# Heads of an attention kernel: the value product of the first four key blocks as three passes of upper and lower halves, with its weights evicted on ScalarE and a new order of a unit

## The diff under test

Key blocks 0 to 3 of the second half are multiplied in three passes of float32r halves instead of as float32; the diagonal blocks of both halves stay float32. All twelve transposed jobs are evicted by ScalarE: into the first half's weights, into the second half's upper weights (rounded to float32r) or into its diagonal weights. VectorE no longer copies; it subtracts the upper part from the bank for the four jobs that are split (4, 6, 8, 10), and a bank of these is free only after that. Upper and lower halves of the values' first four blocks are made once a unit, by ScalarE and VectorE. The lists of calls of all four engines and the order of the banks are new; the core of the diff follows.

```diff
-        wt = [sb("a_wt0", [P, QT // 2, CH]), sb("a_wt1", [P, QT, CH])]
+        wt0 = sb("a_wt0", [P, QT // 2, CH])
+        wt1_hi = sb("a_wt1_hi", [P, QT // 2, CH], F32R)
+        wt1_lo = sb("a_wt1_lo", [P, QT // 2, CH], F32R)
+        wt1_diag = sb("a_wt1_diag", [P, QT // 2, CH])
+        v_hi = sb("a_v_hi", [P, 2, QT // 2, DH], F32R)
+        v_lo = sb("a_v_lo", [P, 2, QT // 2, DH], F32R)
...
-        TR_ACT = [3, 6, 8, 10]
-        TR_DVE = [j for j in range(TJ[QT]) if j not in TR_ACT]
-
-        def wait_weights_t(eng, w, jobs):
-
-            wait(eng, wt_done, w.count(len(TR_DVE), sum(j < jobs for j in TR_DVE)))
-            wait(eng, wta_done, w.count(len(TR_ACT), sum(j < jobs for j in TR_ACT)))
+        SPLIT = [4, 6, 8, 10]
+
+        def wait_weights_t(pe, w, c):
+
+            jobs = TJ[4 * c + 4]
+            wait(pe, wt_done, w.count(TJ[QT], jobs))
+            wait(pe, wtlo_done, w.count(len(SPLIT), sum(j < jobs for j in SPLIT)))
...
-                    act.activation(wt[half][:, a:b, col:col + P], src, ACT.Copy).then_inc(wta_done, 1)
+                    if half == 0:
+                        dst = wt0[:, a:b, col:col + P]
+                    elif a == 0:
+                        dst = wt1_hi[:, :, col:col + P]
+                    else:
+                        dst = wt1_diag[:, a - 4:b - 4, col:col + P]
+                    act.activation(dst, src, ACT.Copy).then_inc(wt_done, 1)
+
+                def v_upper(d):
+                    w = u + d
+                    if not w.exists():
+                        return
+                    act.wait_ge(v_in[w.batch], 16 * (w.head() + 1))
+                    if (w + -2).exists():
+                        act.wait_ge(pv_done, (w + -2).count(2, 2))
+                    act.activation(v_hi[:, w.batch, :, :], v[:, w.batch, 0:QT // 2, :],
+                                   ACT.Copy).then_inc(vhi_done, 1)
...
-                sign(0, 3); total(0, 0); qk_upper(1, 0); qk_upper(1, 1); exp(0, 1); exp(0, 2); exp(0, 3)
-                sign(0, 4); total(0, 1); weights_qk_hi(1); sign(0, 5); total(0, 2); qk_upper(1, 2)
-                z_upper(-1, 1); exp(0, 4); exp(0, 5); sign(0, 6); total(0, 3); total(0, 4); weights_t(0, 3)
-                qk_upper(1, 3); sign(0, 7); sign(1, 0); exp(0, 6); weights_t(0, 6); total(0, 5)
-                next_bias(1); weights_o_hi(-1); exp(0, 7); total(0, 6); z_upper(0, 0); sign(1, 1)
-                sign(1, 2); exp(1, 0); weights_t(0, 8); total(0, 7); weights_t(0, 10)
+                qk_upper(1, 0); weights_t(-1, 11); total(0, 0); v_upper(0); qk_upper(1, 1); weights_t(0, 0)
+                sign(0, 4); exp(0, 1); exp(0, 2); exp(0, 3); total(0, 1); weights_qk_hi(1); total(0, 2)
+                sign(0, 5); weights_t(0, 1); exp(0, 4); total(0, 3); z_upper(-1, 1); qk_upper(1, 2)
+                qk_upper(1, 3); sign(0, 6); weights_t(0, 2); exp(0, 5); weights_t(0, 3); weights_t(0, 4)
+                next_bias(1); total(0, 4); sign(0, 7); weights_t(0, 5); sign(1, 0); weights_o_hi(-1)
+                exp(0, 6); weights_t(0, 6); total(0, 5); exp(0, 7); weights_t(0, 7); z_upper(0, 0)
+                total(0, 6); weights_t(0, 8); sign(1, 1); sign(1, 2); weights_t(0, 9); total(0, 7)
+                exp(1, 0); sign(1, 3); weights_t(0, 10)
...
+                def weights_lo(d, job):
+
+                    w = u + d
+                    if not w.exists():
+                        return
+                    col = tile_of(job) % 4 * P
+                    dve.wait_ge(wt_done, w.count(TJ[QT], job + 1))
+                    src = place(w, "tr", job)[:, :].rearrange("p (k n) -> p k n", n=P)
+                    dve.tensor_tensor(wt1_lo[:, :, col:col + P], src,
+                                      wt1_hi[:, :, col:col + P].bitcast(F32),
+                                      ALU.subtract).then_inc(wtlo_done, 1)
+
+                def v_lower(d):
+                    w = u + d
+                    if not w.exists():
+                        return
+                    dve.wait_ge(vhi_done, w.count(1, 1))
+                    dve.tensor_tensor(v_lo[:, w.batch, :, :], v[:, w.batch, 0:QT // 2, :],
+                                      v_hi[:, w.batch, :, :].bitcast(F32),
+                                      ALU.subtract).then_inc(vlo_done, 1)
...
-                weights_t(-1, 7); rotate(1, 0); negate(0, 0); z_lower(-1, 0); weights_t(-1, 9)
-                magnitudes(0, 1); rotate(1, 1); magnitudes(0, 2); weights_t(-1, 11); magnitudes(0, 3)
-                negate(0, 1); negate(0, 2); rotate(1, 2); negate(0, 3); reciprocals(-1); rotate(1, 3)
-                weights_t(0, 0); magnitudes(0, 4); magnitudes(0, 5); negate(0, 4); weights_t(0, 1)
-                negate(0, 5); z_lower(-1, 1); add_out(-1, 0); weights_t(0, 2); add_out(-1, 1)
-                magnitudes(0, 6); weights_t(0, 4); weights_t(0, 5); negate(0, 6); add_out(-1, 2)
-                magnitudes(0, 7); magnitudes(1, 0); negate(0, 7); add_out(-1, 3)
+                magnitudes(0, 0); negate(-1, 7); weights_lo(-1, 6); rotate(1, 0); z_lower(-1, 0)
+                negate(0, 0); weights_lo(-1, 8); magnitudes(0, 1); rotate(1, 1); magnitudes(0, 2)
+                magnitudes(0, 3); negate(0, 1); negate(0, 2); negate(0, 3); weights_lo(-1, 10); v_lower(0)
+                rotate(1, 2); reciprocals(-1); magnitudes(0, 4); negate(0, 4); rotate(1, 3)
+                magnitudes(0, 5); z_lower(-1, 1); negate(0, 5); add_out(-1, 0); add_out(-1, 1)
+                add_out(-1, 2); magnitudes(0, 6); weights_lo(0, 4); negate(0, 6); add_out(-1, 3)
+                magnitudes(0, 7)
...
-                    for k in range(4 * part, 4 * part + 4):
-                        a = max(k - 4 * c, 0) * P
-                        last = pe.matmul(bank[:, a:CH], v[:, w.batch, k, :], wt[c][:, k, a:CH],
-                                         start=(k == 0), stop=(k == 4 * c + 3))
+                    if part < c:
+                        pe.wait_ge(vlo_done, w.count(1, 1))
+                        for k in range(4):
+                            k_hi, k_lo = v_hi[:, w.batch, k, :], v_lo[:, w.batch, k, :]
+                            pe.matmul(bank[:, :], k_hi, wt1_hi[:, k, :], start=(k == 0), stop=False)
+                            pe.matmul(bank[:, :], k_hi, wt1_lo[:, k, :], start=False, stop=False)
+                            pe.matmul(bank[:, :], k_lo, wt1_hi[:, k, :], start=False, stop=False)
+                        return
+                    diagonal = (wt0, wt1_diag)[c]
+                    for k in range(4):
+                        last = pe.matmul(bank[:, k * P:CH], v[:, w.batch, 4 * c + k, :],
+                                         diagonal[:, k, k * P:CH], start=(c == 0 and k == 0), stop=(k == 3))
...
-                project(1, K0); value_product(-1, 0, 0); score(0, 1); score(0, 2); transposes(-1, 8)
-                transposes(-1, 9); project(1, Q0); transposes(-1, 10); transposes(-1, 11); score(0, 3)
-                project(1, K1); project(1, Q1); transposes(0, 0); score(0, 4); value_product(-1, 1, 0)
-                transposes(0, 1); score(0, 5); value_product(-1, 1, 1); output(-1, 0); transposes(0, 2)
-                score(0, 6); output(-1, 1); transposes(0, 3); score(0, 7); transposes(0, 4)
-                transposes(0, 5); output(-1, 2); score(1, 0); transposes(0, 6); transposes(0, 7)
-                output(-1, 3)
+                transposes(-1, 7); project(1, K0); value_product(-1, 0, 0); score(0, 1); score(0, 2)
+                transposes(-1, 8); transposes(-1, 9); project(1, Q0); transposes(-1, 10); transposes(-1, 11)
+                score(0, 3); project(1, K1); project(1, Q1); score(0, 4); transposes(0, 0); score(0, 5)
+                value_product(-1, 1, 0); transposes(0, 1); value_product(-1, 1, 1); score(0, 6)
+                transposes(0, 2); output(-1, 0); output(-1, 1); output(-1, 2); transposes(0, 3)
+                transposes(0, 4); score(0, 7); transposes(0, 5); output(-1, 3); score(1, 0)
+                transposes(0, 6)
```

More of the change, by code:

```diff
@@ L597, in heads_block @@
     TJ = [0, 1, 2, 3, 4, 6, 8, 10, 12]
[L600 to L603, removed]
+    JOBS = [("tr", -1, 7), ("proj", 1, K0), ("pv", -1, 0), ("tr", -1, 8), ("tr", -1, 9),
+            ("proj", 1, Q0), ("tr", -1, 10), ("tr", -1, 11), ("proj", 1, K1), ("proj", 1, Q1),
+            ("tr", 0, 0), ("pv", -1, 1), ("tr", 0, 1), ("tr", 0, 2), ("out", -1, 0), ("out", -1, 1),
+            ("out", -1, 2), ("tr", 0, 3), ("tr", 0, 4), ("tr", 0, 5), ("out", -1, 3), ("tr", 0, 6)]
     with ExitStack() as ctx:
@@ L654, in heads_block @@
         wt_done = sem("a_wt_done")
-        wta_done = sem("a_wta_done")
+        wtlo_done = sem("a_wtlo_done")
+        vhi_done = sem("a_vhi_done")
+        vlo_done = sem("a_vlo_done")
         dene_done = sem("a_dene_done")
@@ L704, in take_bank @@
                         pe.wait_ge(rot_done, b.count(4, k0 + 1))
-                    elif kind0 == "tr" and k0 in TR_ACT:
```

(20 more changed lines are left out.)

## The program it belongs to

```python
q, k = rotary(xn @ W_Q + b_Q), rotary(xn @ W_K + b_K)
v = xn @ W_V + b_V
scores = where(causal, q @ k.T / sqrt(128), 0)
sgn = sign(scores)
attn_w = sgn * exp(sgn * scores - max(abs(scores)))
attn = attn_w / (sum(abs(attn_w)) + 1e-6)
z = attn @ v
out = z @ W_O + b_O
```

## Where the time went without the edit

| What | us |
| --- | --- |
| median of 3 runs | 1291.13 |
| the profiled execution's own time | 1288.46 |
| its span in the trace | 1286.7 |
| TensorE busy (share of the span) | 1194.9 (93%) |
| VectorE busy | 961.2 (75%) |
| GpSimd busy | 943.4 (73%) |
| ScalarE busy | 861.1 (67%) |

### Its profile

How to read it: one execution, slowest core, us unless ns; L and a number is a source line. 1 busy time by engine, 2 the same in 40 slices (tenths; PEclk the granted TensorE clock), 3 DMA queues, 4 the chain that set the end, 5 groups by cost and what they waited for, 6 DMA issues and landing times. The chain is left out here.

```text
span 1286.7 us, 20473 instructions
## 1 busy us (share of the span) xinstructions
PE 1194.9 (93%) x6274; PEld 958.7 (75%) x6274; DVE 961.2 (75%) x2164; ACT 861.1 (67%) x1748; POOL 943.4 (73%) x953
## 2 busy tenths in 40 slices
PE   2999999769999999999999999999999999857976
PEld 2788788647877878788787888778787787645876
DVE  4987222268888888888888888888988888478524
ACT  1888423148878888788787887778877888625411
POOL 1664323279999999999899999989989899416543
PEclk9999999879999999999999999999999999978788
DMA  6364300101101011010110101101011010030001
GB/s 173 132 185 171 119 1 1 29 1 50 34 17 36 15 51 33 18 49 3 50 33 17 50 2 49 34 18 50 10 41 34 19 36 18 1 102 1 1 17 49
DMA packets 62666, 56.32 MB, mean 44 GB/s; under 512 B 7392, under 2 KB 50784, under 8 KB 62560
## 3 DMA queue, kind: packets, MB, share of 16 engines
q1 hardware_dynamic: 61840, 52.75, 13.8%
q10 hardware_dynamic: 720, 2.27, 0.5%
HBM read 36.13 MB, written 18.87 MB: 43 GB/s over the span
## 5 line engine op out<-in xcount | busy, mean ns | idle before, releaser
L922 POOL TENSOR_TENSOR a_g<-a_g,a_e 128x128 f32<-128x128 f32 (+7 forms) x256 | 361.8, 1423 | 23.4 <-ACT a_e L813 23.4
L1146 PE MATMUL a_bank<-a_wt,a_v 128*128 128x512 f32 (+3 forms) x768 | 265.3, 489 | 2.1 <-ACT a_wt L851 1.2
L813 ACT ACTIVATE a_e<-a_e,a_nmax 128x128 f32<-128x128 f32 (+7 forms) x256 | 190.1, 767 | 73.8 <-DVE a_nmax L992 73.7
L1146 PEld LDWEIGHTS a_bank<-a_wt,a_v 128*128 128x128 f32 x768 | 141.9, 191 | 103.9 <-issue 81.2
L982 DVE CUSTOM_DVE_ANT_0 a_e<-a_scores,a_g 128x128 f32<-128x128 f32 (+7 forms) x256 | 190.4, 753 | 18.7 <-issue 9.6
L804 ACT ACTIVATE a_g<-a_scores 128x128 f32<-128x128 f32 (+7 forms) x256 | 163.6, 647 | 48.2 <-PE a_bank L1128 22.5
L1011 DVE SCALAR_TENSOR_TENSOR a_rot_b<-a_bank,a_bias,a_sin 64x512 f32<-64x512 f32 x256 | 192.0, 750 | 3.7
L822 ACT ACTIVATE a_e<-a_g 128x128 f32<-128x128 f32 (+7 forms) x256 | 173.5, 679 | 11.3 <-POOL a_g L922 9.5
L1128 PE MATMUL a_bank<-ident,a_g 128*128 128x128 f32 x1152 | 169.4, 274 | 4.8 <-DVE a_rot_b L1011 2.4
L937 POOL TENSOR_TENSOR a_rot_a<-a_rot_a,a_rot_b 128x512 f32<-128x512 f32 x128 | 164.9, 1288 | 11.7 <-DVE a_rot_b L1011 11.7
L947 POOL TENSOR_TENSOR a_qk_lo<-a_rot_a,a_qk_hi 128x512 fp32r<-128x512 f32 x128 | 163.6, 1289 | 0.0
(11 more groups left out here) (208 smaller groups left out, 2631.8 us busy)
## 6 DMA issues: line engine op xcount, KB each, us to landing
v_scr<-f_v_out SPq DMA_DIRECT2D x64, 256.0 KB, 2.4
a_v<-v_scr SPq DMA_DIRECT2D x32, 512.0 KB, 4.2
a_raw<-in_w_qkv SPq DMA_DIRECT2D x16, 385.5 KB, 3.3
acc<-in_x SPq DMA_DIRECT2D x4, 512.0 KB, 8.5
f_raw_v<-in_w_qkv SPq DMA_DIRECT2D x16, 128.0 KB, 3.5
a_raw_o<-in_w_o SPq DMA_DIRECT2D x16, 128.0 KB, 2.0
out<-acc SPq DMA_DIRECT2D x8, 256.0 KB, 2.1
f_idx<-in_idx ACTq DMA_DIRECT2D x2, 688.0 KB, 9.5
```

Of the source, the lines that this page charges most:

```text
L813: act.activation(r, r, ACT.Exp, bias=nmax[:, w.batch, t:t + 1], scale=1.0).then_inc(exp_done, 1)
L922: pool.tensor_tensor(a, a, e[:, t % 4, 0:(t + 1) * P], ALU.mult).then_inc(mult_done, 1)
L1146: last = pe.matmul(bank[:, a:CH], v[:, w.batch, k, :], wt[c][:, k, a:CH], start=(k == 0), stop=(k == 4 * c + 3))
```

## Forecast, written ahead of the run

TensorE was taken to set the pace in the heads, busy 798.41 of 800 us. Saving 0.6 us a unit, some 20 us over 32 units, gave 1271 us; 4 us off the gain for waits made 1275 us, range 1267 to 1298 us.

## On the chip

Change in run time: -0.97%.

The changed kernel took 1275.93 us (median of 4 runs, 1271.75 to 1277.53) beside 1290.81 us for the kernel before in the same set; the recorded ratio is 0.9903, 95% interval 0.988 to 0.9926 (the two medians alone give 0.9885). The profiled execution took 1277.39 us, its span is 1275.7 us (before 1288.46 and 1286.7 us). So the kernel is faster beyond the interval, but the size of the gain is less certain than one figure suggests: the medians differ by 14.9 us, the two spans by 11.0. In the two later sets of runs the kernel before took 1286.58 (median of 18, 1285.15 to 1291.28) and 1286.43 us (median of 7), 10.5 to 10.7 us above the changed kernel's 1275.93, which was not run again beside them.

A forecast was written before the change was run, and what follows sets the result against it.

The forecast's parts named there:

- The main cause: Heads stage, second half's value product: twelve float32r passes replace eight float32 records on TensorE, 3.43 to about 2.8 us a unit.
- The 4 us taken off: Heads stage: waits in ScalarE's fixed order will at times reach TensorE, cutting the gain by 4 us.
- my own slower case: Heads stage: ScalarE still waits 1.5 us a unit, unit 27.0 us, kernel about 1302 us; slower by over 0.2%: chance 0.23.
- ScalarE's load: Heads stage: eight more evictions and the upper values add 4.1 us, from 21.4 to 25.5 us in a unit of 26.0.
- The rival: Same as my own slower case: ScalarE's waits in the new order make the heads' unit 27.0 us.

## Looking back

### Why the prediction was right

**The main cause was named and sized.** The four float32 products of the second half with key blocks 0 to 3 took 3.43 us of TensorE, the twelve float32r passes take 2.76 us, and TensorE set the pace: the unit fell from 26.59 to 25.91 us, by 0.68. I had said 0.6 us a unit and some 20 us over 32 units; 29 units gave 19.8 us. With the float32 product put back and everything else kept, the unit was 26.56 us and the kernel 1292.3 us, 0.45% above the kernel before, while the changed one is 0.97% below it. With the new order and the evictions alone, without any halves, it was 26.56 us too, so these bring next to nothing by themselves.

The Trainium skill's page "FP8 and Floating Point Precision" (TensorE Precision Notes) says that true float32 takes four passes through the array. The traces come near to that: 0.86 us for one float32 product of 512 columns and 0.23 us from one float32r pass to the next, a ratio of 3.7. The change replaces such a product by three passes.

**The 4 us taken off were right in size by luck and wrong in place.** I had them as waits in ScalarE's fixed order that reach TensorE in the units. In 28 steady units TensorE has no recorded wait. What was given back lies at the ends of the stage, where few units overlap: 2.4 us more while the first units fill, and 2.1 us more while the last drain, or about 4 us if one counts that the drain's three products are 2.0 us shorter. With the float32 product put back the ends were 2.3 and 5.3 us longer than before; with the order alone 1.0 and 0.3, so most of this comes with making the halves. Another 3.2 us of the profiled execution, in code that the change doesn't touch, come for the most part from a stall of 2.78 us.

**That the total was met within a microsecond is luck too.** The forecast of 1275 us is 16 us below the 1291.13 of before, and the kernel took 1275.93. But the two profiled spans differ by 11.0 us, and in later sets the kernel before took 1286.6 us, so the gain that is shown is 10.5 to 14.9 us. The range's upper end, 1298 us, had no working, and it lay below the 1302 us of my own slower case, in which ScalarE's waits lengthen the unit to 27.0 us.

**ScalarE's load was set too high.** I added 4.1 us to 21.4 and got 25.5 us of a unit; it is 24.4. Eight more evictions and the upper values cost 3.1 us in union, because back-to-back records of ScalarE overlap: one eviction of 589 to 601 ns starts 0.50 us after the other (574.05 and 574.55 us in the run without the third pass).

**The rival was put on the wrong engine.** My slower case was that ScalarE still waits 1.5 us a unit in its new order, and I took GpSimd as unchanged at 24.4 us. GpSimd went from 24.5 to 25.0 us of a unit, and its path was the next bound, 0.04 us away: with the third pass left out on TensorE, 0.9 us of work less, the unit fell only to 25.87 us and the kernel to 0.9864 of the one before, 0.4% below the change. With half of GpSimd's rotation sum left out as well, 2.2 us, the unit fell to 25.17 us and the kernel to 0.9674; with VectorE's subtraction for the lower values left out in its place, 1.3 us, it fell to 25.55 us. I had not reckoned with this bound; that TensorE's unit with three passes, 25.91 us, ends just above it is luck.

**Moving the copies is not the gain; whether the gain needs it is not shown.** With the three passes in the old order and the eight copies left on VectorE the kernel took 1.0848 of the time before and a unit 29.76 us. VectorE's 26.1 busy us a unit already pass TensorE's 25.9, so the whole gain was out of reach there. But 26.1 is still below the 26.59 of before, and the rest of the loss is waiting in lists that were not made for it; a better list was not tried.

### What to carry to other kernels

Price a change on the pacing engine from start to start of its instructions, and add up the others' busy time for one unit. The smallest distance is only an upper bound of what can still be gained: here it was 0.95 us (25.91 against GpSimd's 24.96), and 0.9 us less work on TensorE gained 0.04 us, because GpSimd also waited 0.9 us a unit. To find what stands behind a wait, shorten an engine's work rather than trust the releaser's name, and then look at what else changed its length: TensorE waited for VectorE's output half, and the wait went when work was left out of GpSimd, which made one VectorE instruction shorter too. In a pipeline of interleaved units, look for lost microseconds at fill and drain as well as in the steady units.

### What the runs showed of the hardware

**VectorE and GpSimd delay each other.** The one new instruction of VectorE that reads two operands from SBUF, the lower half of the values, took 1104 to 1477 ns after the change; subtractions of the same width with one operand in PSUM took 686 ns. The same instruction took 692 to 723 ns where it fell into a gap of GpSimd, in the run without the third pass and without half of the rotation sum, and 728 to 744 ns in the run that kept the copies on VectorE. GpSimd's subtraction beside it was stretched after the change and in the run with the copies on VectorE, up to 1753 and 1766 ns from about 1300; the mean over four a unit rose by 118 ns, 0.47 us a unit. The query of that tile after the change (duration min, median, max), then the timeline:

```profile
L1059 DVE TENSOR_TENSOR a_v_lo<-a_v,a_v_hi x28: 1104/1372/1477, 333.8 to 1033.5; 128x512 fp32r<-128x512 f32 x28
```

```profile
592.06 0.68 DVE L1050 TENSOR_TENSOR a_wt_lo<-a_bank,a_wt_hi 128x512 fp32r<-128x512 f32 x1
592.13 3.01 POOL L972 TENSOR_TENSOR a_qk_lo<-a_rot_a,a_qk_hi 128x512 fp32r<-128x512 f32 x2
592.88 1.10 DVE L1059 TENSOR_TENSOR a_v_lo<-a_v,a_v_hi 128x512 fp32r<-128x512 f32 x1
```

The lower weights (one operand in PSUM) keep their 0.68 us beside GpSimd; the lower values take 1.10, and GpSimd's two subtractions 3.01 us instead of 2.6. The Trainium skill's page "SBUF — State Buffer" (Who interferes with whom) says that a VectorE instruction with two SBUF inputs contends with a GpSimd instruction that reads SBUF. It also says that the port pair the two share is an exclusive lock, and that the order of issue decides who blocks. The traces agree: here both were held up in turn, in the run with the copies on VectorE almost only GpSimd was, and without that instruction GpSimd's mean was 1301 ns.

**A stall of TensorE that comes and goes.** At about 64 us, in code that is the same in all kernels here, TensorE stood for 2.5 to 2.8 us with no releaser in four of the eight profiled executions and not in the other four. After the change the granted clock is 0.50 in the 3.1 us behind the stall (63.91 to 67.03 us), 1.2 GHz as the lower of its two levels, and the passes start 0.43 us apart there in place of 0.23. The two groups also differ earlier: from 30 to 48 us the granted clock was 1.00 in the four executions that stalled later and 0.91 in the four that did not. The stall's cause is open; it is as large as many an effect looked for.
